# Turning each unit's high and low halves with two DMA transposes

### What does this kernel compute?

```python
# layer 0, per head
qkv = einsum('oc,bchw->bohw', qkv_w, group_norm(x)) + qkv_b
w = softmax(einsum('bct,bcs->bts', q * scale, k * scale), axis=-1)
a = einsum('bts,bcs->bct', w, v)
x = x + einsum('oc,bchw->bohw', proj_w, a) + proj_b
# layer 1
hn = group_norm(x); q, k, v = conv1x1(hn, ...)
attn = softmax(einsum('bci,bcj->bij', q, k) * scale, axis=-1)
x = x + conv1x1(einsum('bcj,bij->bci', v, attn), proj_w, proj_b)
```

### Which lines change?

Each unit's turn becomes two transposes of 128 x 1024 float16. The one of the high half waits for ScalarE's high half and the ring place, the one of the low half for GpSimd's low half. In each slot SyncE first issues the low half of the unit three slots back, and then the high half of the unit two slots back. Readers of a turned unit wait for both.

```diff
-                def turn(k, layer, b, u):
+                def turn(k, layer, b, u, half):
...
-                    sp.wait_ge(lo_done, k + 1)
+                    sp.wait_ge((hi_done, lo_done)[half], k + 1)
                     if before in UNIT_SLOT:
                         sp.wait_ge(piece_done, consumer_no(unit_no(*before)) + 1)
-                    sp.dma_start_transpose(dst.rearrange("p s j t -> p (s j) t"), probs_both[k % BOTH_SLOTS])\
+                    sp.dma_start_transpose(dst[:, half], (probs_hi, probs_lo)[half][k % BOTH_SLOTS])\
                       .then_inc(turned[k % BOTH_SLOTS], DMA_INC)
...
                 for b, s in ALL_SLOTS:
-                    turned_slot = earlier(b, s, 3)
-                    if turned_slot in UNIT_NO:
-                        layer, u = unit_at(*turned_slot)
-                        turn(UNIT_NO[turned_slot], layer, turned_slot[0] - layer, u)
+                    for half in (1, 0):
+                        turned_slot = earlier(b, s, 2 + half)
+                        if turned_slot in UNIT_NO:
+                            layer, u = unit_at(*turned_slot)
+                            turn(UNIT_NO[turned_slot], layer, turned_slot[0] - layer, u, half)
...
                 def wait_turned(k):
-                    pe.wait_ge(turned[k % BOTH_SLOTS], (k // BOTH_SLOTS + 1) * DMA_INC)
+                    pe.wait_ge(turned[k % BOTH_SLOTS], (k // BOTH_SLOTS + 1) * 2 * DMA_INC)
...
                     if k >= BOTH_SLOTS:
-                        act.wait_ge(turned[k % BOTH_SLOTS], k // BOTH_SLOTS * DMA_INC)
+                        act.wait_ge(turned[k % BOTH_SLOTS], k // BOTH_SLOTS * 2 * DMA_INC)
```

### What does the profiler show before the change?

One profiled execution on the slowest core, in us unless ns is written; L12 is line 12 of the kernel. 1 busy time (PEld: TensorE's weight loads), 2 busy tenths in 40 slices (PEclk: granted clock), 3 DMA queues, 4 the chain that ended last, 5 costly groups with the idle time before them and its releaser, 6 DMA issues.

```text
span 3124.5 us, 61548 instructions
## 1 busy us (share of the span) xinstructions
PE 2701.7 (86%) x25344; PEld 1695.0 (54%) x25344; DVE 1408.8 (45%) x2896; ACT 1909.1 (61%) x2704; POOL 1843.7 (59%) x1220
## 2 busy tenths in 40 slices
PE   8577599987899798997899878996989978998688
PEld 6345354664457554664546644564546645466346
DVE  4243463355524554345634555345643456245403
ACT  1485677547764577556775577655775567755441
POOL 0375667557765577556774477655775567745441
PEclk7698799998999899998999989998999989999889
DMA  5297786588666786667856776667866778566612
GB/s 180 74 167 144 160 158 124 114 159 154 136 122 129 145 167 140 123 140 151 159 115 126 152 159 134 128 126 141 168 141 117 148 150 154 116 126 123 135 28 68
DMA packets 1315863, 421.80 MB, mean 135 GB/s; under 512 B 1251456, under 2 KB 1300736, under 8 KB 1312128
## 3 DMA queue, kind: packets, MB, share of 16 engines
q1 hardware_dynamic: 1315584, 417.87, 67.0%
HBM read 92.72 MB, written 23.07 MB: 37 GB/s over the span
## 4 chain that ended last, share of the span: by engine, by line
PE 66%; DVE 10%; ACT 9%; DMA 5%; POOL 4%; issue 3%; POOLq 0%; ACTq 0%; DVEq 0%; SPq 0%
PE work L712 36%; PE scores L712 10%; PE work L786 10%; PE scores L739 7%; ACT probs L891 3%; DMA probs_t<-probs_hl 3%; DVE small L964 3%; PE work L761 2%; ACT z_staging L937 2%; POOL probs_hl L1136 2%; ACT probs_hl L901 2%; DVE gn_stats L1047 2%; DMA wide<-w_wide 1%; POOL nat L1141 1%; DVE small L1082 1%
## 5 line engine op out<-in xcount | busy, mean ns | idle before, releaser
L1136 POOL TENSOR_TENSOR probs_hl<-probs,probs_hl 128x1024 f16<-128x1024 f32 x576 | 1227.7, 2139 | 195.3 <-ACT probs_hl L901 191.6
L964 DVE TENSOR_REDUCE small<-scores 128x1 f32<-128x1024 f32 x576 | 701.7, 1218 | 1023.7 <-PE scores L739 606.4
L891 ACT ACTIVATE probs<-scores,small 128x1024 f32<-128x1024 f32 x576 | 688.1, 1195 | 743.1 <-DVE small L969 718.4
L901 ACT ACTIVATE probs_hl<-probs 128x1024 f16<-128x1024 f32 x576 | 604.0, 1049 | 25.4 <-DMA probs_t<-probs_hl 17.5
L739 PE MATMUL scores<-nat 64*128 64x512 f16 x3072 | 418.1, 410 | 230.6 <-ACT probs L891 227.6
L1147 POOL TENSOR_TENSOR att_u<-pv_staging,att_u 128x256 f16<-128x256 f32 (+1 forms) x171 | 97.4, 580 | 593.7 <-DVE pv_staging L995 593.7
L786 PE MATMUL work<-probs_t,nat 128*64 128x256 f16 x6144 | 386.8, 286 | 39.8 <-DMA probs_t<-probs_hl 39.8
L739 PEld LDWEIGHTS scores<-nat 64*128 64x128 f16 x3072 | 137.9, 99 | 460.9 <-ACT probs L891 191.9
L786 PEld LDWEIGHTS work<-probs_t,nat 128*64 128x64 f16 x6144 | 361.4, 117 | 48.0 <-issue 43.0
L712 PE MATMUL work<-probs_t,att_u 128*128 128x128 f16 x6144 | 369.0, 224 | 8.5 <-DMA probs_t<-probs_hl 4.7
L712 PEld LDWEIGHTS work<-probs_t,att_u 128*128 128x128 f16 x6144 | 362.9, 101 | 12.7 <-ACT staging L923 5.0
(11 more groups left out here) (109 smaller groups left out, 2461.9 us busy)
## 6 DMA issues: line engine op xcount, KB each, us to landing
wide<-w_wide SPq DMA_DIRECT2D x24, 1024.0 KB, 5.5
xin_g<-x SPq DMA_DIRECT2D x8, 2048.0 KB, 9.3
wqkv_pair<-w_pairs SPq DMA_DIRECT2D x32, 512.0 KB, 4.8
x_z<-x SPq DMA_DIRECT2D x8, 2048.0 KB, 9.4
y<-x_z SPq DMA_DIRECT2D x32, 512.0 KB, 3.3
probs_t<-probs_hl SPq DMA_TRANSPOSE x576, 4.4
wqkv_pair<-w_pairs SPq DMA_DIRECT2D x32, 256.0 KB, 3.8
x_z<-w_qkv_t SPq DMA_DIRECT2D x1, 3072.0 KB, 14.9
```

Of the source, the lines that this page charges most:

```text
L891: nc.scalar.activation(probs32[k % P32_SLOTS], scores[:, k % BANKS0, :, :].rearrange("p a t -> p (a t)"), ACT.Exp, bias=exp_bias[:, k % BA ...
L901: nc.scalar.activation(probs_hi[k % BOTH_SLOTS], probs32[k % P32_SLOTS], ACT.Copy).then_inc(hi_done, 1)
L964: v.tensor_reduce(neg_max[:, k % BANKS0:k % BANKS0 + 1], scores[:, k % BANKS0, :, :], AX.XY, ALU.max, negate=True).then_inc(neg_max_done, 1)
L1136: g.tensor_tensor(probs_lo[k % BOTH_SLOTS], probs32[k % P32_SLOTS], probs_hi[k % BOTH_SLOTS], ALU.subtract).then_inc(lo_done, 1)
```

### How fast was the old version?

| | before |
|---|---|
| time, median of 3 runs | 3122.53 us (3119.84 to 3124.54) |
| profiled execution, its own time / span | 3126.32 / 3124.5 us |
| TensorE matmuls busy | 2701.7 us, 86% |
| ScalarE busy | 1909.1 us, 61% |
| GpSimd busy | 1843.7 us, 59% |
| VectorE busy | 1408.8 us, 45% |
| share of 16 DMA engines, hardware queue | 67.0% |
| DMA transposes | 576, 4.4 us from issue to landing |
| mean granted TensorE clock | 0.928 |

### What happened to the run time?

The kernel now needs 2.0% more time.

| | before | after |
|---|---|---|
| time, median | 3121.69 us (3119.84 to 3124.54) | 3186.03 us (3181.57 to 3189.11) |
| span of the profiled execution | 3124.5 us | 3187.2 us |
| TensorE's wait for the wide weights | 9.0 us in 8 places | 58.2 us in 8 places |
| TensorE's and ScalarE's waits for turns | 44.5 and 17.5 us | 40.8 and 10.0 us |
| matmuls work<-wide,x_z, busy | 175.4 us | 190.9 us |

The ratio of the times is 1.0204, with a 95% interval of 1.0187 to 1.0222: the changed kernel is 64 us slower. The median of before is of four runs here, where the table ahead has that of three.

What follows compares the result with a forecast made beforehand. The prediction took the kernel as bound by TensorE over most of its span. From 3122.5 us it took off 20 for sooner turns and added 40 for the late wide-weights load: 3142.5, predicted as 3143 us, range 3112 to 3172.

Steps and rivals of the forecast that it cites:

- The place of the load: SyncE's queue, slot 24: wide-weights load waits behind unit 22's high half, so starts only after the second product, about 525.56 us.
- The stall: TensorE at the wide weights, seven batches: stands about 6 us in place of about 1.1; 7 x 4.9 = 34 us lost.
- shared engines and refilling: Around the seven stalls: transposed halves share the engines and work behind refills, raising the loss from 34 to 40 us.
- The gain: TensorE's and ScalarE's 57.3 us of waits for turns: low half lands about 1.4 us sooner; 20 us taken off.
- The sum: Whole kernel: 3122.5 - 20 + 40 = 3142.5 us; slower by over 0.2% given chance 0.70.
- The prediction's way to a faster kernel: Nearly all turn waits go, weights stall half made up later: 3122.5 - 45 + 20 = 3097 us; faster, chance 0.17.

### Why the prediction had the direction and the place right and the size wrong

**The place of the load: right, and it is the main cause.** The changed kernel lost its 64 us because SyncE issues the load of the wide weights behind a transpose that waits for TensorE. (A unit is 128 rows of one head's scores, its turn the transpose, and a slot the step of the program in which one unit is made.) The prediction said that the high half of unit 22, issued a slot early, waits for the second product of slot 24 to free its place in the ring of turned units, and that the load of the wide weights behind it in SyncE's order starts only after it. The trace of the changed kernel shows just that, 1.36 us behind the product's end, where in the kernel before the load went out 1.78 us ahead of the product's start (520.91 and 522.69). With that one load moved ahead of the high half, and all 1152 transposes kept, the kernel took 3116.61 us in place of 3186.03; with whole turns and only this load held back until the product's end it took 3176.83 us. The loss is thus the order, and not the doubled requests. The Trainium skill (DMA: Bandwidth & Descriptors, Anatomy of one DMA — SWDGE (gpsimd) path) notes that DMA engines do not wait on semaphores, and that any such wait happens on the issuing sequencer, before the dispatch; the trace agrees, as the hardware queue moved no packet from 515.7 to 520.3 us, within the 7.9 us in which SyncE stood at the wait of the half ahead of the load, though the product that the load itself waits for had ended at 515.66 us (507.72 + 7.94).

**The stall: mis-sized.** The prediction took 6 us of standing against 1.1, 4.9 us more in each of the seven batches that have layer 0 beside layer 1. The first stall was 7.83 us, and over the run the waits for these weights grew from 9.0 to 58.2 us, 49.2 us or 7.0 per batch. Two things were off. The load's 4.9 us was read where no transpose was issued right ahead of it or behind it; with one half issued 1.28 us ahead and the next 0.67 us behind it took 6.5 us (521.63 to 528.10), and with a whole turn 0.42 us behind it, in the run that only held the load back, 5.8 us (526.75 to 532.56). The medians of the eight loads are 4.8 us from issue to landing in the kernel before, 6.1 in the changed one and 5.7 in the run that held the load back. That the transposes beside the load make it land later fits these numbers, but no run tested it by itself. And the 1.1 us of before was a mean that the last batch's 4.8 us carries, in which nothing changed; the other seven had 4.2 us between them, 0.6 each.

**The clock: a term that was missing.** The prediction allowed 6 us for shared engines and refilling, and nothing for TensorE's clock. After the first stall the granted clock was 0.51 in the stretch from 527 to 534 us, 1.2 GHz in place of 2.4, and the 24 matmuls took 8.17 us in place of 5.35. In the seven batches they took 6.7 to 8.2 us, 2.2 us more on the mean, and all matmuls of that kind took 15.5 us more (190.9 against 175.4). With 30 matmuls put into each stall the weights came as late as in the changed kernel, the clock stayed at 1.00, the matmuls took 5.35 us and the time fell by 17 us, from 3186.03 to 3169.26. The term could have been read ahead: in the last batch of the kernel before, TensorE stands 4.85 us for the same weights, and the 24 matmuls behind that take 7.37 us. The Trainium skill (TensorE: Matmul & The Clock Gate, Part 1: The HAM clock gate) says that a gate in front of the array sets its clock by how busy it has been lately; the trace agrees.

**The gain: mis-sized, and not for the reason given.** The prediction took 20 us off because the low half, with half the data left, lands sooner. The landing did fall from 4.4 to 3.3 us, 1.1 us where 1.4 was estimated. But TensorE's waits on turned units fell only from 44.5 to 40.8 us and ScalarE's from 17.5 to 10.0. The split alone, with both halves three slots behind the unit, took 3109.14 us, 12 us below the kernel before; the same halves with the high one a slot early, and the load in its old place, took 3116.61 us. So the split is worth about 12 us and the early slot takes some 7 back even without the stall. With the early slot the gain is confined to the first batch: from the first transpose to the second product of slot 24 it takes 373.0 us before, 364.2 with the split alone and 368.8 with the early slot too, and from there on, from one load of the wide weights to that of the next batch, 362.8, 361.8 and 362.9 us (means of six). Why the early slot costs was not isolated: TensorE's waits on turned units are 42.0 us with it and 33.4 without, and SyncE's own waits for ring places on layer 0's products 359.6 and 304.9 us, which fits a queue held up more often, but no run tells that from another cause.

**The sum.** Forecast: 40 - 20 = 20 us. Measured: 64. By the batches it reads so: the wide load of one batch comes 372.6 us after that of the batch before where it was 362.8 (means of six), so 9.8 us, of which 7.0 are the longer wait and 2.2 the clock; the last 0.6 is not assigned. Seven batches make 69 us, and the first part of the run gave some back: from the first transpose to the second product of slot 24 it is 5.9 us shorter than before (517.48 - 150.4 against 522.69 - 149.7). 69 - 6 = 63 us, and the profiled spans differ by 62.7. The prediction's way to a faster kernel, in which half the stall is made up later, did not happen: a batch grew by the whole of its stall.

### What carries over to other kernels?

When an issue in an in-order queue is moved ahead, list the waits it carries and ask of each what stands behind it: here one ring place freed by a product held back a 1 MB load that had to land during that same product. A stall of a dense TensorE stretch can cost more than its length: look whether the matmuls behind it ran at the lower clock. Here that was 1.4 to 2.8 us on stalls of 7.4 to 7.8. And a change made of two edits is best tried as two, since here the split alone gained 12 us and the early slot on top of it lost 77 (3186.03 - 3109.14).

### What did the runs show of the hardware that was not expected?

A transpose of half the size is no half-price request for SyncE, its issuing engine: the issue of one of 128 x 1024 took 1.23 us at the least and 1.28 in the median, where one of 128 x 2048 took 1.32 us at the least and 1.92 in the median. It lands in 3.3 us where the whole one takes 4.4, and twice as many of them left the share of the DMA engines where it was, 66.9% against 67.0%:

```profile
L637 SPq DMA_TRANSPOSE probs_t<-probs_hl x1152: 1231/1277/6125, 150.4 to 3171.3; - x192
...
DMA to landing us min/median/max: 3.0/3.3/9.3
```

What a stall costs in clock did not follow from its length alone. After 7.4 to 7.8 us of idle time the 24 matmuls took 6.7 to 8.2 us, after 5.8 to 6.3 us, in the kernel that only holds the load back, 7.2 to 7.9, and after 4.85 us, in the last batch of the kernel before, 7.37. After 1.8 us or less they took 5.35 each time, in all the kernels. What set the difference between stalls of one length, such as 8.17 us after 7.83 and 6.71 after 7.42, was not isolated.
